# Loops of eight expert tiles with one offset loaded per tile, on TensorE and ScalarE

### Which function is being tuned?

```python
def _L0_ffn_ref(x, router_w, router_bias, gate_w, up_w, down_w, sgate_w, sup_w, sdown_w):
    TOPK = 4
    flat = x.reshape(B * T, D)                      # 2048 x 256
    scores = jax.nn.softmax(flat @ router_w.T + router_bias, axis=-1)
    topk_scores, topk_idx = jax.lax.top_k(scores, TOPK)
    topk_scores = topk_scores / jnp.clip(topk_scores.sum(axis=-1, keepdims=True), 1e-12, None)
    h = jax.nn.silu(jnp.einsum('nd,ehd->neh', flat, gate_w)) * jnp.einsum('nd,ehd->neh', flat, up_w)
    expert_out = jnp.einsum('neh,edh->ned', h, down_w)
    sel = jnp.take_along_axis(expert_out, topk_idx[:, :, None], axis=1)
    out = (sel * topk_scores[:, :, None]).sum(axis=1)
    out = out + jax.nn.silu(flat @ sgate_w.T) * (flat @ sup_w.T) @ sdown_w.T
    return out.reshape(B, T, D)
x = x + _L0_xattn_ref(ctx, _layernorm(x), ctx, ...)
x = x + _L0_ffn_ref(_layernorm(x), ...)
```

### What does the change do?

The loops of TensorE and ScalarE hold eight tiles (`BODY`) in place of four; the other engines' loops stay. TensorE's body begins with down(j), then turn(j+3), then gate and up(j+2), so that the cyclic order of its matmuls is as before, and the loop is split at another place of it. Every tile's offset is loaded by itself, ahead of its down projection on TensorE and ahead of its step on ScalarE, where four were loaded together before. On TensorE the loop ran over 23 bodies of four tiles; it runs over 10 bodies of eight, with eight tiles written out before and eight after it.

```diff
--- before.py
+++ after.py
@@ -72,6 +72,8 @@
 REGION = N + P
 NO_TOKENS = E * REGION
 DEPTH = 2
+BODY = 2 * UNROLL
+assert SLOT_TILES % BODY == 0
 
 
 def stage_plan():
@@ -767,41 +769,56 @@
 
                 return load_numbers(pe, offs[0:1, bass.ds(k, n)], (E - 1) * WORDS, OFFSETS_BOUNDED)
 
-            def step(k, r, w):
-
-                fixed = isinstance(k, int)
-                if not fixed or k < SLOT_TILES:
-                    pe.wait_ge(ld_xg[r], 16 * (k // UNROLL + 1) if fixed else (k - r) * (16 // UNROLL) + 16)
+            def turn_rows(k, r):
+
+                pe.wait_ge(ld_xg[r], 16 * (k // UNROLL + 1) if isinstance(k, int) else (k - r) * (16 // UNROLL) + 16)
+                for i in range(C):
+                    mm = pe.transpose(s_bank[r % 2][:, i * P:(i + 1) * P], xg[:, r, i * P:(i + 1) * P], ident[:, :])
+                mm.then_inc(x_full, 1)
+
+            def gate_and_up(k, r):
+
+                q = r % 2
+                pe.wait_ge(w_rdy, k + 1)
+                pe.wait_ge(x_rdy, k + 1)
+                for a in range(2):
                     for i in range(C):
-                        mm = pe.transpose(s_bank[r % 2][:, i * P:(i + 1) * P], xg[:, r, i * P:(i + 1) * P], ident[:, :])
-                    mm.then_inc(x_full, 1)
-                if not fixed or 1 <= k <= SLOT_TILES:
-                    q = (r - 1) % 2
-                    pe.wait_ge(w_rdy, k)
-                    pe.wait_ge(x_rdy, k)
-                    for a in range(2):
-                        for i in range(C):
-                            mm = pe.matmul(m_bank[q][:, a * P:(a + 1) * P], gate_up[q][:, 2 * i + a, :], xT[q][:, i, :],
-                                           start=i == 0, stop=i == C - 1)
-                    mm.then_inc(g_full, 1)
-                if not fixed or k >= DEPTH:
-                    q = r % 2
-                    pe.wait_ge(h_rdy, k - 1)
-                    if not fixed or k >= 4:
-                        pe.wait_ge(yo_rdy, k - 3)
-                    pe.matmul(y_bank[q][:, 0:D], hidden[q], weights[:, bass.ds(w + C * D, D)],
-                              start=True, stop=True).then_inc(y_full, 1)
-
-            w = load_offsets(0, UNROLL - DEPTH)
-            for k in range(UNROLL):
-                step(k, k, w[k - DEPTH] if k >= DEPTH else None)
-            with pe.Fori(1, SLOT_TILES // UNROLL) as i:
-                w = load_offsets(i * UNROLL - DEPTH, UNROLL)
-                for r in range(UNROLL):
-                    step(i * UNROLL + r, r, w[r])
-            w = load_offsets(SLOT_TILES - DEPTH, DEPTH)
-            for k in range(DEPTH):
-                step(SLOT_TILES + k, k, w[k])
+                        mm = pe.matmul(m_bank[q][:, a * P:(a + 1) * P], gate_up[q][:, 2 * i + a, :], xT[q][:, i, :],
+                                       start=i == 0, stop=i == C - 1)
+                mm.then_inc(g_full, 1)
+
+            def project_down(k, r, w):
+
+                q = r % 2
+                pe.wait_ge(h_rdy, k + 1)
+                if not isinstance(k, int) or k >= 2:
+                    pe.wait_ge(yo_rdy, k - 1)
+                pe.matmul(y_bank[q][:, 0:D], hidden[q], weights[:, bass.ds(w + C * D, D)],
+                          start=True, stop=True).then_inc(y_full, 1)
+
+            def tile(j, r, w):
+
+                project_down(j, r % UNROLL, w)
+                if not isinstance(j, int) or j + 3 < SLOT_TILES:
+                    turn_rows(j + 3, (r + 3) % UNROLL)
+                if not isinstance(j, int) or j + 2 < SLOT_TILES:
+                    gate_and_up(j + 2, (r + 2) % UNROLL)
+
+            turn_rows(0, 0)
+            turn_rows(1, 1)
+            gate_and_up(0, 0)
+            turn_rows(2, 2)
+            gate_and_up(1, 1)
+            def body(first):
+
+                for r in range(BODY):
+                    w, = load_offsets(first + r, 1)
+                    tile(first + r, r, w)
+
+            body(0)
+            with pe.Fori(1, SLOT_TILES // BODY - 1) as i:
+                body(i * BODY)
+            body(SLOT_TILES - BODY)
 
 
             pe.wait_ge(x_rdy, SLOT_TILES)
@@ -922,17 +939,13 @@
             act.wait_ge(offs_rdy, 1)
             act.wait_ge(ld_w, 64)
             place_gate_up(0, load_offsets(0, 1)[0])
-            for i in range(2):
-                w = load_offsets(i * UNROLL + 1, UNROLL)
-                for r in range(UNROLL):
-                    step(i * UNROLL + r, r, w[r])
-            with act.Fori(2, SLOT_TILES // UNROLL - 1) as i:
-                w = load_offsets(i * UNROLL + 1, UNROLL)
-                for r in range(UNROLL):
-                    step(i * UNROLL + r, r, w[r])
-            w = list(load_offsets(SLOT_TILES - UNROLL + 1, UNROLL - 1))
-            for k in range(SLOT_TILES - UNROLL, SLOT_TILES + DEPTH):
-                step(k, k % UNROLL, w.pop(0) if w else None)
+            for k in range(BODY):
+                step(k, k % UNROLL, load_offsets(k + 1, 1)[0])
+            with act.Fori(1, SLOT_TILES // BODY - 1) as i:
+                for r in range(BODY):
+                    step(i * BODY + r, r % UNROLL, load_offsets(i * BODY + r + 1, 1)[0])
+            for k in range(SLOT_TILES - BODY, SLOT_TILES + DEPTH):
+                step(k, k % UNROLL, load_offsets(k + 1, 1)[0] if k + 1 < SLOT_TILES else None)
 
             gates = sorted(SH_AT)
             for t in range(NT):
```

### Where does the old version spend its time?

One profiled execution on the slowest core, in us unless ns is written; L12 is line 12 of the kernel. 1 busy time (PEld: TensorE's weight loads), 2 busy tenths in 40 slices (PEclk: granted clock), 3 DMA queues, 4 the chain that ended last, 5 costly groups with the idle time before them and its releaser, 6 DMA issues. The chain is left out here.

```text
span 628.6 us, 11216 instructions
## 1 busy us (share of the span) xinstructions
PE 527.1 (84%) x2875; PEld 298.5 (47%) x2876; DVE 389.8 (62%) x1239; ACT 311.3 (50%) x641; POOL 288.4 (46%) x385
## 2 busy tenths in 40 slices
PE   2656969998898797979989898989989998999990
PEld 1222223333343242422423564568878887888650
DVE  2446877768669875797655247245555555555486
ACT  1311746675565563645576130146766777667200
POOL 4615350162612644204161067616666666666462
PEclk8768998999999997998999999989999999999996
DMA  9797593039800498101002995935544555444592
GB/s 216 167 195 152 133 119 36 28 113 141 91 2 28 111 224 131 55 2 62 28 29 78 439 379 178 302 106 150 154 154 146 153 156 154 150 154 132 210 413 92
DMA packets 59511, 90.55 MB, mean 144 GB/s; under 512 B 7479, under 2 KB 50263, under 8 KB 58967
## 3 DMA queue, kind: packets, MB, share of 16 engines
q1 hardware_dynamic: 49494, 66.69, 43.7%
q0 software_dynamic: 7680, 21.37, 9.8%
q10 hardware_dynamic: 2304, 2.10, 1.0%
HBM read 55.56 MB, written 34.28 MB: 143 GB/s over the span
## 5 line engine op out<-in xcount | busy, mean ns | idle before, releaser
L1253 DVE TENSOR_REDUCE mx<-m_bank 128x1 f32<-128x512 f32 x256 | 167.4, 684 | 72.7 <-PE m_bank L678 70.9
L864 ACT ACTIVATE weights<-s_bank 128x512 f32<-128x512 f32 x256 | 141.9, 604 | 103.4 <-PE s_bank L666 102.8
L678 PE MATMUL m_bank<-weights 96*128 96x512 bf16 x256 | 100.9, 402 | 16.8 <-DMA weights<-parts 9.9
L1072 POOL DMA_INDIRECT choice_rows<-late,dest_k x96 | 94.1, 981 | 35.3 <-POOL dest_k L1064 24.6
L666 PE MATMUL s_bank<-weights 99*128 99x512 bf16 x256 | 98.9, 394 | 9.7 <-DMA weights<-mrow 8.6
L784 PE MATMUL m_bank<-late,early 128*128 128x128 f32 x768 | 103.0, 278 | 0.0
L784 PEld LDWEIGHTS m_bank<-late,early 128*128 128x128 f32 x768 | 94.8, 194 | 0.3 <-ACT early L895 0.2
L1033 POOL DMA_INDIRECT slot_rows<-xrow,slot_i x64 | 62.4, 975 | 51.2 <-DVEq L1241 31.6
L692 PE MATMUL o_bank<-weights 128*32 128x512 f32 x512 | 72.5, 640 | 0.0
L1370 DVE TENSOR_TENSOR late<-m_bank,late 128x128 f32<-128x128 f32 x96 | 28.0, 292 | 57.5 <-ACT late L906 57.5
L666 PEld LDWEIGHTS s_bank<-weights 99*128 99x128 bf16 x256 | 25.4, 100 | 72.3 <-ACT weights L864 30.9
(11 more groups left out here) (159 smaller groups left out, 767.8 us busy)
## 6 DMA issues: line engine op xcount, KB each, us to landing
late<-slot_rows SPq DMA_DIRECT2D x96, 134.0 KB, 2.1
weights<-in_wall SPq DMA_DIRECT2D x4, 3072.0 KB, 21.4
weights<-parts SPq DMA_DIRECT2D x36, 256.0 KB, 10.8
weights<-choice_rows SPq DMA_DIRECT2D x16, 512.0 KB, 10.2
parts<-early SPq DMA_DIRECT2D x16, 384.0 KB, 2.9
slot_rows<-zeros SPq DMA_DIRECT2D x33, 134.0 KB, 3.3
weights<-parts SPq DMA_DIRECT2D x24, 128.0 KB, 4.6
early<-in_ctxT SPq DMA_DIRECT2D x4, 512.0 KB, 5.6
```

Source lines behind the costliest of these rows:

```text
L678: pe.matmul(m_bank[n % M_BANKS][:, :], qs[b % 2][0:SHIFT_ROW, h, t * P:(t + 1) * P], ks[b % 2][0:SHIFT_ROW, h, :], start=True, stop=True). ...
L864: act.activation(expo[s % P_RING], s_bank[s % S_BANKS][:, :], ACT.Exp, scale=SCALE).then_inc(exp_done, 1)
L1072: pool.indirect_dma_start(choice_rows, bass.IndirectOffsetOnAxis(ap=dest_k[r][:, 0:1], axis=0), yo[:, r, :], None).then_inc(z_out[r], 16)
L1253: dve.tensor_reduce(mx[:, g % 2, t * GH + j:t * GH + j + 1], m_bank[n % M_BANKS][:, :], AX.X, ALU.max, negate=True).then_inc(m_done, 1)
```

### How fast was the old version?

| what | value |
|---|---|
| time, median of 3 runs | 628.46 us (624.8 to 630.4) |
| the profiled execution: time, span | 630.41 us, 628.6 us |
| busy in the span: TensorE, VectorE, ScalarE, GpSimd | 84%, 62%, 50%, 46% |
| 450 to 500 us, within the expert loop: TensorE, VectorE, ScalarE, GpSimd busy | 45.36, 29.18, 34.35, 33.03 us |
| granted clock from 450 to 500 us | 1.00 |
| ScalarE, one tile: SiLU (L906), scaled copy (L916), weights copied (L895) | 0.28, 0.47, 0.61 us |
| expert tiles on TensorE, first and last turn | 414.1 and 581.3 us |

### What was expected?

TensorE was taken to bound the expert loop: 18.5 us of old gaps less 4 us for new heads and 0.5 us for single loads saves 14 us, 628.5 - 14 = 614.5 us. Predicted 615 us, from 610 to 623 us.

### Did it help?

The edit saved 3.4% of the run time.

The kernel took 606.31 us (median of 4 runs, 600.88 to 609.08), against 626.63 us (624.34 to 630.4) for the kernel before in the same comparison: a ratio of 0.966 with a 95% interval of 0.957 to 0.975. It was forecast at 615 us, from 610 to 623 us.

The account below looks back on a forecast made before the run.

Parts of the forecast that it names:

- That TensorE bounds the loop and that its heads are the idle time: Expert loop: TensorE bounds, a down projection every 1.55 us; once in four tiles it loses 0.82 us at the head.
- The 1.36 us a tile reckoned for ScalarE: Expert loop: ScalarE needs about 1.36 us a tile, so it follows TensorE with little slack.
- The gaps of before: TensorE's old loop: 22 branches back at 0.82 us and one entry at 0.42 us, 18.5 us together.
- The new heads: TensorE's changed loop: nine branches back, each with one load, at an estimated 0.4 to 0.5 us, about 4 us.
- 0.4 us of load and 0.4 us of branch: Old loop head on TensorE: four loads put at about 0.4 us and the branch at about 0.4 us.
- That single loads would be hidden: Single loads behind TensorE's gate and up matmuls, about 1 us long: nearly all hidden, 0.5 us in all kept.
- The way to a slower kernel: Each single load shows 0.2 us or more at all 96 tiles: 19 us, about 633 us; slower by over 1%: 0.06.
- The place of the load was taken to matter: TensorE's loop: single loads stand behind gate and up matmuls, which keep the array busy about 1 us, hiding nearly all.
- the point estimate's sum: Whole kernel: 628.5 us less a saving of 14 us, all on the path, gives 614.5 us.

### Why was the prediction right in kind and too small in size?

The main cause is that TensorE's stream of instructions no longer runs dry at the head of the loop. Before, the branch back and a load of four register offsets made the array wait 0.87 us at each of 22 heads. Now nine heads, each with one offset, cost about 0.09 us, and the loads elsewhere nothing. In the profiled executions the first down projection to the last takes 165.84 us before and 146.95 us after, 18.9 us less, beside the 20.3 us between the medians (626.63 and 606.31 us). Loading one offset per tile is enough for it: with that alone, in the loop of before with its four tiles and all its branches, the loop lost 0.2 us in place of 19.1 us.

In the table a head is the place of the branch back, a loss is the step from one down projection to the next less the 1.545 us of a step inside a body, and 146.8 us are 95 such steps. "Turned" means that the body begins with the down projection.

| loop of TensorE | first to last down projection less 146.8 us | loss at a head | median less that of the kernel before |
|---|---|---|---|
| before: not turned, four tiles, one load of four | 19.1 us | 0.87 us | |
| not turned, eight tiles, two loads of four | 12.5 us | 0.88 us, in the middle 0.30 to 0.34 us | -5.0 us |
| turned, four tiles, one load of four | 5.9 us | 0.30 to 0.33 us | -13.0 us |
| not turned, four tiles, loads of two | 5.1 us | 0.24 us | -8.3 us |
| turned, four tiles, single loads | 4.6 us | 0.23 to 0.29 us | -12.1 us |
| turned, eight tiles, single loads | 2.0 us | 0.24 us | -16.6 us |
| not turned, four tiles, single loads | 0.2 us | 0.01 to 0.02 us | -15.5 us |
| the change | 0.2 us | 0.09 us | -20.3 us |

ScalarE has its loop of before in all rows but the last. The medians follow the losses only roughly. With loads of two the loop lost 14.0 us less and the median fell by 8.3 us; with single loads, not turned, it was 18.9 and 15.5 us. Behind the last down projection all traces take 43.5 to 44.4 us, so the rest arises ahead of the loop, and its cause stays open.

Point by point:

- That TensorE bounds the loop and that its heads are the idle time: right. With the gaps gone TensorE was busy for 50.00 us of 50, and no other engine came to hold it; ScalarE had 39.24 us. (The 1.36 us a tile reckoned for ScalarE were a sum of durations that overlap; its busy time was 39.24 us for 32.4 tiles, 1.21 us each.)
- The gaps of before, reckoned at 18.5 us as 22 heads and one entry from the distance between down projection and turn (0.82 us a head): nearly right. By the starts of the down projections a head lost 0.87 us, and all of them 19.1 + 0.8 = 19.9 us, the 0.8 us being what the last two steps are shorter in every kernel.
- The new heads, put at 0.4 to 0.5 us each and 4 us together: this step failed. They cost 0.09 us each (0.22 us the first), about 1 us. The visible 0.82 us had been divided into 0.4 us of load and 0.4 us of branch, and the branch's share carried over as a cost that always shows. But what shows is the sum less what is hidden. Unturned heads lost 0.87 us with four offsets, 0.24 us with two and at most 0.02 us with one, and four offsets in the middle of a body, without a branch, lost 0.31 us. Four against two gives (0.87 - 0.24) / 2 = 0.31 us per offset; with a branch against without, 0.87 - 0.31 = 0.56 us for the branch; and 4 x 0.31 + 0.56 - 0.87 gives 0.9 us that is hidden. These are estimates, three figures from three losses. What checks them is that two offsets without a branch, 0.62 us, showed nothing (0.00 to 0.02 us), and that one offset and a branch, 0.87 us, just under 0.9 us, showed nothing either: single loads alone close the gap. For turned heads the sum does not hold. With four offsets they lost 0.31 us and with one 0.25 us on average, 0.06 us apart where it gives 0.93 us. So how much the turn hides can't be worked out from it, and why the change's own heads still lose 0.09 us stays open.
- That single loads would be hidden, with 0.5 us kept for them: right; it is nothing that shows, 0.00 to 0.01 us a tile. The way to a slower kernel, 0.2 us at each of 96 tiles, fell on the same number.
- The place of the load was taken to matter and the number of branches to be most of the gain. Doubling the body alone, with the loads of four kept, gave 5.0 us of the median; the load of one offset alone, with every branch back left, gave 15.5 us. The single load does the work. Turning is a second way to most of it (the loop lost 5.9 us with the loads of four kept), and neither turning nor doubling is needed beside the single loads.
- ScalarE's part wasn't reckoned. With its old loop (four tiles, four offsets loaded together) beside the new one of TensorE, the loop lost 2.0 us in place of 0.2 us: one SiLU in four starts 0.5 us later, `hidden` is ready 0.24 us ahead of its use and not 0.75 us, and TensorE's stream is held right before a head. The medians (607.5 us against 606.31 us, in two comparisons) don't separate this, the traces do. Beside a loop of TensorE that is not turned the same old loop of ScalarE cost nothing (0.2 us lost).

The traces also show what the hidden part is bounded by where the head follows the down projection. In the kernel before, `hidden` (VectorE's product, which the down projection waits for) is ready 0.75 us before the down projection at a head starts:

```profile
503.81 0.29 DVE L1370 TENSOR_TENSOR late<-m_bank,late 128x128 f32<-128x128 f32 x1 [0.56 <-ACT late L906]
...
504.85 0.60 PE L792 MATMUL misc<-weights,late 128*128 x2
...
506.11 0.44 PE L776 MATMUL s_bank<-ident,late 128*128 128x128 f32 x2 [0.67 <-issue]
```

From `hidden` ready to the next turn it is 1.15 to 1.18 us inside a body and 2.01 us at this head, and the difference is the loss. It was 1.43 us at a load of four without a branch and 1.37 us at a head with two offsets, which again gives about 0.6 us for the branch and 0.3 us for an offset.

The distance from the point estimate's sum, 614.5 us, to 606.3 us is then 18.9 - 14 = 4.9 us from the gaps (3.0 us from the new heads, 1.4 us from the old ones, 0.5 us from the single loads), and 1.8 us from the kernel before, which took 626.63 us in the comparison and not 628.46 us. The remaining 1.5 us are within the spread of the runs, 600.88 to 609.08 us. Whether the changed kernel is faster than the unturned one with single loads stays open: 20.3 and 15.5 us below their own kernels before, with ratios of 0.957 to 0.975 and 0.970 to 0.979, while both traces lose 0.2 us in the loop.

"Runtime: NRT & Kernel Launch" of the Trainium skill, section "Instruction fetch mechanics", puts a TENSOR_LOAD at about 200 ns per register, for registers filled from HBM. These offsets come from SBUF, and the unturned heads with four and two offsets give 0.31 us per offset, which is larger and is the figure used here. In turned heads three more offsets cost 0.06 us, which no cost per register explains by itself.

"Advanced Engine Details and Errata" of the Trainium skill, section "Control Flow Timing", gives a compare-and-branch about 108 ns. The 0.56 us found here for a head's branch is five times that. It also holds the register arithmetic at the head and whatever else goes with the jump; no run here separates them.

### What carries over to other kernels?

A loop's head shows what its loads and its branch take to issue less what the work in flight hides. So measure a head with two sizes of load before carrying a share of a gap over to another form, and measure again where the head moves: the figures of the unturned head did not hold for the turned one. Numbers that a loop body reads into registers are best loaded one at a time, each ahead of its use; here that alone took the losses of 22 heads from 19.1 us to 0.2 us, without unrolling. Where the load must be large, try the head behind the longest stretch of queued work (here behind gate and up, 5.9 us lost in place of 19.1 us), and keep the heads of the engines that feed it short as well.

### What was not expected of the hardware?

- A load of several offsets isn't one cost but grows with their number where the head follows the down projection: an estimated 0.31 us each on TensorE, from losses of 0.87 and 0.24 us at heads with four and two, with at most 0.02 us at heads with one. About 0.9 us of issue is hidden there.
- Where the head follows gate and up, four offsets in place of one add only 0.06 us to the loss, and four offsets at constant addresses ahead of the loop showed nothing where four at addresses from the loop's register, in the middle of a body, showed 0.3 us. Neither is explained.
- The same attention code took 405.57 to 416.99 us up to the first expert tile in the traces of this study, a spread of 11.4 us, more than the whole gain of some variants. The granted clock from 200 to 300 us was 0.91 in the profile before and 0.95 in the one after:

```profile
200.00:300.00 100.00, 84.73 (x450) 31.50 (x449) 76.06 (x170) 53.75 (x101) 41.08 (x42) 0.91 0.43 93
```

```profile
200.00:300.00 100.00, 85.84 (x475) 33.52 (x476) 78.28 (x175) 56.18 (x106) 39.07 (x40) 0.95 0.43 96
```

Both rows have 100 us; the columns after the engines are granted clock, DMA share and GB/s, the first of before, the second of after. Inside the loop bodies nearly all steps from one down projection to the next agreed to 0.01 us from trace to trace, so they settled what the medians couldn't.
